# The inner units of the last expert stage, assigned to partitions in runs of ten

### Which function is being tuned?

```python
h = xf @ W_router + b_router
Sm = jax.nn.softmax(h, axis=-1)
G_ek, idx_ek = jax.lax.top_k(Sm.T, k)
tokens = xf[idx_ek]
tok_g = tokens.reshape(NUM_GROUPS, GROUP_SIZE, k, H)
up = jnp.einsum('gjkh,ghf->gjkf', tok_g, W_up) + b_up[:, None, None, :]
act = jax.nn.silu(up).reshape(E, k, D_FF)
Eout = jnp.einsum('ekf,efh->ekh', act, W_down) + b_down[:, None, :]
weighted = G_ek[..., None] * Eout
y = jnp.zeros((bs, H), dtype=x.dtype).at[idx_ek.reshape(-1)].add(weighted.reshape(-1, H))
```

### Which lines change?

In a block m of the first 1280 inner units, partition p held unit 128 m + p; now it holds unit 10 p + m. The down matrix is read so that a partition gets ten neighbouring rows of 2 KB, in one run of 20 KB; the up matrix is loaded as before, and its columns are picked with a step of ten floats (40 bytes) when TensorE loads them as weights. The up biases of the ten blocks are loaded straight into their place, in runs of ten floats, instead of being loaded as rows and turned by TensorE. The last 85 units and the bias row stay as they were.

```diff
+        def by_runs(w):
+            return w.rearrange("(p c) n -> p c n", c=FM - 1)
+
+        def up_columns(u, c, m):
+            if m == FM - 1:
+                return WU[u][:, c, F - FR:F]
+            return WU[u][:, c, 0:F - FR].rearrange("p (n r) -> p r n", r=FM - 1)[:, m, :]
...
-            sp.dma_start(w[:, m0:whole, :], rows_of(Wd[e, 128 * m0:128 * whole, :])).then_inc(*sem.up(16))
+            sp.dma_start(w[:, m0:whole, :], by_runs(Wd[e, 0:F - FR, :])[:, m0:whole, :]).then_inc(*sem.up(16))
...
-            sp.dma_start(bur, bu[:, 0:F - FR].rearrange("g (m p) -> g m p", p=128)).then_inc(*lb.up(16))
+            sp.dma_start(buT.rearrange("p (g m) -> p g m", m=FM - 1),
+                         bu[:, 0:F - FR].rearrange("g (p m) -> p g m", m=FM - 1)).then_inc(*lb.up(16))
...
-            pe.transpose(g.PS[:, 4, 0:NG * (FM - 1)], bur, g.ident[0:NG * (FM - 1), 0:NG * (FM - 1)])
...
-                    ins = pe.matmul(g.PS[0:rows[m], m % 4, 0:SG], WU[i % 2][:, c, m * 128:m * 128 + rows[m]],
+                    ins = pe.matmul(g.PS[0:rows[m], m % 4, 0:SG], up_columns(i % 2, c, m),
                                     xgT[:, c, :], start=(c == 0), stop=(c == KC - 1))
...
-            dve.tensor_copy(buT, g.PS[:, 4, 0:NG * (FM - 1)]).then_inc(*b_in.up())
```

More of the change, by code:

```diff
@@ L2652, in last_layers @@
         free = WU[1][:].rearrange("p a b -> p (a b)")[:, NT * D:]
-        bur, bul = free[0:NG * (FM - 1), 0:128], free[0:NG, 128:128 + FR]
+        bul = free[0:NG, 0:FR]
         nw, nl, nb = KC * NE, NT * NE, NG * (FM - 1)
@@ L2903, in pe_program @@
             rt.pe_slots()
-            pe.wait_ge(*b_in.at(2))
+            pe.wait_ge(*b_in.at(1))
             pe_tokens(0)
@@ L2923, in act_program @@
             rt.act_softmax()
-            act.wait_ge(*b_in.at(2))
+            act.wait_ge(*lb.at(32))
+            act.wait_ge(*b_in.at(1))
             act.wait_ge(*ones_row.at(2))
```

### Where does the old version spend its time?

One profiled execution on the slowest core, in us unless ns is written; L12 is line 12 of the kernel. 1 busy time (PEld: TensorE's weight loads), 2 busy tenths in 40 slices (PEclk: granted clock), 3 DMA queues, 4 the chain that ended last, 5 costly groups with the idle time before them and its releaser, 6 DMA issues. The chain is left out here.

```text
span 2920.8 us, 31294 instructions
## 1 busy us (share of the span) xinstructions
PE 2458.3 (84%) x10763; PEld 1564.8 (54%) x10763; DVE 1615.5 (55%) x3786; ACT 827.6 (28%) x1857; POOL 587.5 (20%) x563
## 2 busy tenths in 40 slices
PE   3899947999956888887395899999999889959787
PEld 1355446999944777774362355444554434536343
DVE  9999353132424888886325899554893363531010
ACT  0155011111112666664121366203660210111010
POOL 0000065455303444440102000000000101012211
PEclk9999957999977998988598999999999899979898
DMA  4000363776724555560635455212441522359997
GB/s 135 0 1 28 120 186 106 256 234 216 259 74 127 147 146 137 148 133 0 205 109 186 153 169 172 101 62 91 160 165 44 181 98 82 125 187 348 342 355 241
DMA packets 194922, 440.29 MB, mean 151 GB/s; under 512 B 24507, under 2 KB 44715, under 8 KB 194286
## 3 DMA queue, kind: packets, MB, share of 16 engines
q1 hardware_dynamic: 156958, 344.67, 35.4%
q0 software_dynamic: 37808, 93.63, 12.3%
HBM read 394.14 MB, written 43.87 MB: 150 GB/s over the span
## 5 line engine op out<-in xcount | busy, mean ns | idle before, releaser
L2132 PE MATMUL psum<-x_res,HH 125*128 125x512 f32 (+1 forms) x960 | 351.7, 525 | 20.6 <-DVE x_res L2322 20.6
L2132 PEld LDWEIGHTS psum<-x_res,HH 125*128 125x128 f32 x960 | 181.3, 193 | 180.2 <-issue 156.2
L1109 POOL DMA_INDIRECT recd<-edge_records,edge_slots x160 | 195.2, 1220 | 292.3 <-issue 285.6
L1476 POOL DMA_INDIRECT hg<-HT,srcidx x196 | 191.1, 975 | 287.8 <-PE psum L1597 153.6
L1638 ACT ACTIVATE hg<-hg,ex 128x129 f32<-128x129 f32 x784 | 235.2, 389 | 1.6
L1597 PE MATMUL psum<-hg,Dh 128*125 128x258 f32 x784 | 219.9, 442 | 3.4 <-ACT hg L1638 1.9
L2122 PE MATMUL psum<-W,XO 128*125 128x512 f32 x480 | 207.4, 593 | 0.0
L1597 PEld LDWEIGHTS psum<-hg,Dh 128*125 128x125 f32 x784 | 168.4, 220 | 40.4 <-issue 2.6
L1143 PE MATMUL psum<-xgT,w 128*128 128x187 f32 x1024 | 171.0, 326 | 4.1 <-DMA w<-in_L_ffn_w 4.1
L1143 PEld LDWEIGHTS psum<-xgT,w 128*128 128x128 f32 x1024 | 164.5, 192 | 8.8 <-DMA w<-in_L_ffn_w 6.2
L1152 PE MATMUL psum<-sums_room,w 128*128 128x187 f32 x1024 | 166.1, 322 | 0.0
(11 more groups left out here) (535 smaller groups left out, 4007.0 us busy)
## 6 DMA issues: line engine op xcount, KB each, us to landing
w<-in_L_ffn_w SPq DMA_DIRECT2D x64, 1024.0 KB, 15.1
wd<-in_L_ffn_W_down SPq DMA_DIRECT2D x24, 2560.0 KB
MK<-CT SPq DMA_DIRECT2D x80, 625.0 KB
wu<-in_L_ffn_W_up SPq DMA_DIRECT2D x8, 2730.0 KB, 16.8
wd_ahead<-in_L_ffn_W_down SPq DMA_DIRECT2D x6, 2560.0 KB
rows<-ROWS POOLq DMA_DIRECT2D x24, 625.0 KB, 7.3
w<-in_L_ffn_W SPq DMA_DIRECT2D x18, 512.0 KB
t<-in_L_ffn_tv_W SPq DMA_DIRECT2D x16, 512.0 KB
```

The lines of the kernel that those rows point to most:

```text
L1109: pool.indirect_dma_start(out=g.recd, out_offset=bass.IndirectOffsetOnAxis(ap=g.posi[:, c:c + 1], axis=0), in_=g.E8[:, c, :], in_offset=No ...
L1476: pool.indirect_dma_start(out=hg[j % RING][:, c, :], out_offset=None, in_=g.HT, in_offset=bass.IndirectOffsetOnAxis(ap=g.srcidx[:, j * CH ...
L2132: return pe.matmul(flat[:, at:at + x1 - x0], HH[:, k, h * DH + c * 128:h * DH + c * 128 + 128], z[n % 4][:, x0:x1], start=(k == 0 and i < ...
```

### What were the times without the change?

| what | value |
|---|---|
| time, median of 3 | 2932.91 us |
| time of the profiled execution | 2922.75 us |
| its span | 2920.8 us |
| mean granted TensorE clock | 0.911 of full speed |
| TensorE matmul busy, whole span | 2458.3 us (84%) |
| TensorE matmul busy, 2640 to 2684 us | 43.00 of 44 us, clock 1.00, 347 GB/s |
| the same, 2684 to 2725 us | 33.56 of 41 us, clock 0.93, 346 GB/s |
| the same, 2768 to 2811 us | 34.41 of 43 us, clock 0.90, 350 GB/s |
| the same, 2852 to 2885 us | 32.86 of 33 us, clock 0.94, 347 GB/s |

### What happened to the run time?

The kernel now needs 0.55% more time.

The changed kernel takes 2946.67 us (median of 10 runs, 2943.0 to 2957.31) against 2932.76 us for the kernel before (median of 10, 2923.48 to 2935.77): 13.9 us slower, ratio 1.0055 with a 95% interval of 1.004 to 1.0071.

What follows compares the result with a forecast made beforehand. Weight transfers were taken to bind the stage, with TensorE the other bound. The smaller saving, of up to 37 us and 42 us, less waits at the last matrices, was about 30 us: 2903 us forecast, range 2888 to 2945.

Steps and rivals of the forecast that it cites:

- I expect it to stay hidden: Up product: a strided weight load, 193 ns, was to stay hidden behind a 301 ns matmul, so the step costs nothing.
- The strongest other way that I had named: Strided up-weight load costs double: phases 11.87 to some 23.7 us, kernel ends about 2998 us; chance of slower overall 0.23.
- The bound of the transfers: Weight transfers bind from about 2640 us; 20 KB down runs lift 325 GB/s to 399, ending up to 37 us sooner.
- TensorE's own bound: After 2660.61 us, up phases, down pairs and token turns sum to 203 us, ending at 2864, 42 us earlier.
- the biases would not matter: Up biases loaded straight into place: one transpose and one copy saved, counted as nothing.

### Why was the prediction wrong?

**The main cause.** The kernel became 13.9 us slower because TensorE loads the up weights with a step of 40 bytes. Such a load no longer hides behind the 156-column matmul beside it, and an up phase, the up product of one group of experts, takes 19.47 us in place of 11.87. With only this step put into the kernel before, it took 2951.33 us (ratio 1.0065, 1.0043 to 1.0087), and the expert stage, from the first turn of token rows to the end, took the same 337.8 us as with the whole change, against 320.6 before. With only this step taken out of the changed kernel, it took 2919.39 us (ratio 0.9957, 0.9942 to 0.9973).

**The step that failed: "I expect it to stay hidden".** The prediction put the price of the strided load at nothing. I had set a weight load of 193 ns beside a matmul of 301 ns and read 108 ns of slack out of it. Neither number is a pace, since records of one engine overlap. The pace of the up phase is 11.87 us / 88 = 135 ns for a load with its matmul, and a load at full price has a pace of 230 ns ((19.47 - 1.08) / 80, where 1.08 us are the eight loads of the last block at 135 ns). So the step costs 95 ns at each of 80 loads, 7.6 us a phase. The recorded load grew by 129 ns, from 193 to 322, more than even the 108 ns that I had read as slack. How far below 135 ns the load without a step lies no trace shows, as the matmul hides it.

**What the price follows.** Not the fact of a step, and not its length: with 8 bytes the phase took 11.88 us, with 12 bytes 15.31, with 16, 20 and 40 bytes 19.98, 19.02 and 19.47. A price for each 16-byte stretch of SBUF that a load touches fits all of it to within 3% (four elements touch two stretches with a step of 8 bytes, three with 12, four from 16 on). The Trainium skill, SBUF — State Buffer, section Door 1: The DMA port swizzle, states the same mechanism: lines of 16 bytes, full rate with at least two accesses to a line. By that rule the traces agree, with 11.88 us at two accesses to a line and 19 to 20 us at one. That section of the Trainium skill also says that one can stride for free over 4 fp32; read as a step of four elements this does not hold here: a step of four, 16 bytes, took 19.98 us, and a step of three 15.31; the measurement decides.

**Where 60 us went.** Seven up phases grew by 7.6 us and the first, which runs at the lower clock in part, from 13.61 to 20.04: 59.6 us more work for TensorE. The expert stage grew by 17.2. The rows of the two chains that show it, kernel before first, then the changed one (start us, us, what; up phases 1, 3 and 8, and for the kernel before the down pair ahead of the last up phase):

```profile
2603.11 13.61 PE psum L2868 x88
...
2660.61 11.87 PE psum L2868 x88
...
2852.08 11.43 PE psum L2889 x44
2863.51 11.86 PE psum L2868 x88
```

```profile
2614.65 20.04 PE psum L2876 x88
...
2686.19 19.47 PE psum L2876 x88
...
2887.23 19.46 PE psum L2876 x88
```

From the start of the first up phase to that of the third, TensorE had its down matrices in time in both kernels, and the step cost its full price: 57.5 us became 71.5, a loss of 14.0. From the third to the eighth the kernel before was held up by its transfers and took 202.9 us, 40.6 for a group; the changed kernel, at TensorE's own pace, took 201.0, 40.2 for a group. There the step cost nothing on balance. From the start of the eighth to the last matmul 43.0 us became 47.9 (2935.15 us is the end of that matmul in the changed kernel). So the loss is small because the new pace of TensorE happens to lie just where that of the transfers had been.

What the step could use up, the kernel before had lost in two ways. It waited 31.7 us for down matrices (24.1, 6.1 and 1.5 us). And around those waits the clock was granted at 1.2 GHz for some us at a time. The first and the last of the five such stretches behind the second up phase, and the sum of all five (length, TensorE busy with instructions, clock, DMA share, GB/s):

```profile
2708.94:2712.35 3.41, 3.41 (x10) 0.50 1.06 371
...
2848.89:2855.71 6.82, 3.63 (x10) 0.50 1.05 356
sum 34.12, PE 17.95; mean PE 3.59
```

TensorE worked for 17.95 us at half the clock, where its down matmuls follow one another every 0.86 us in place of 0.43, which cost half of that time, 9.0 us: 3.63 us of it make the down pair at 2852.08 us 1.8 us longer than the 9.60 us of others. In the changed kernel the clock is 1.00 from 2640 us on. Waits and clock are 40.7 of the 42.4 us by which 59.6 exceeds 17.2; the rest are small gaps.

The strongest other way that I had named, a strided load that costs double, was the right one in its mechanism. Its sum, 2998 us, was too high since it let the whole phase double to 23.7 us, where the pace went from 135 to 230 ns, and swallowed 30 us of waits, where 42 us were there to be swallowed.

**The bound of the transfers held, the rate was mis-sized.** That the stage was bound by transfers was right. I had taken 399 GB/s from a window with up weights and 325 from one with down rows, and so a gain of 23% and up to 37 us from longer runs. With the 20 KB runs alone the rate went from 348 to 353 GB/s in 40 us windows to 369 to 372, about 6%, and the kernel gained 11.3 us. So without the step, too, the 2903 us forecast would have been missed, by 16 us. The two short windows misled me, as other ones of before show (DMA view of the kernel before: 2690 to 2696 us, then 2708 to 2711, then 2714 to 2720):

```profile
DMA packets 505, 2.33 MB, mean 388 GB/s; under 512 B 35, under 2 KB 35, under 8 KB 505
...
DMA packets 579, 1.19 MB, mean 395 GB/s; under 512 B 0, under 2 KB 0, under 8 KB 579
...
DMA packets 926, 1.81 MB, mean 302 GB/s; under 512 B 94, under 2 KB 94, under 8 KB 926
```

For 3 us, with no small packet among them, down rows of 2 KB arrived at 395 GB/s, as fast as the longer up rows; from 2714 us on, with 94 packets under 512 bytes among them, at 302. These last six microseconds made half of the window that I had read as the rate of down rows. With the 20 KB runs alone the same dip shows (2762 to 2768 us, then 2738 to 2744 of that kernel):

```profile
DMA packets 170, 2.32 MB, mean 387 GB/s; under 512 B 18, under 2 KB 18, under 8 KB 61
...
DMA packets 519, 2.01 MB, mean 335 GB/s; under 512 B 84, under 2 KB 84, under 8 KB 519
```

In both kernels the windows rich in small packets have the low rates. That the token gathers and output additions, which GpSimd issues in that time, are what slows them fits these windows but was not tried by taking them away, and why runs of 20 KB still gain 6% over a whole period stays open.

**TensorE's own bound was right** as a sum, but for the step: with the runs alone an up phase took 11.87 us and two down pairs 19.04 us. It was not reached, since 18.0 us of waits for down matrices remained. It put the last matmul at 2864 us, 263.8 us after the first turn of token rows; with the 59.6 us of the step this is 323.4 us, and in the changed kernel it is 323.4 (2611.78 to 2935.15 us). That the biases would not matter fits their cost: the transpose and the copy that went took 0.24 us each, 120 us ahead of the expert stage.

### What carries over to other kernels?

Before a layout moves a step into TensorE's weights, compare the pace of the phase (its time over its number of loads) with the price of a strided load, here 230 ns for 128 float32 columns; the mean durations of overlapping records show no slack. Keep at least two float32 elements of a load in each 16 bytes: here runs of 2 units cost TensorE nothing and gave 2921.57 us, 9.1 us less than the kernel before, while runs of 10 cost 59.6 us of work for transfers that alone gain 11.3. A stage that is bound by transfers can swallow much of such a price, here 42 of 60 us, but only where TensorE was waiting or ran at the lower clock. And a rate for the whole stage is to be read from windows as long as the period of the work, not from a short one that may hold a gather.

### What did the runs show of the hardware?

A float32 weight load of 128 columns, beside a matmul of 156 columns at the full clock, has a pace of 224 to 236 ns when every element lies in a 16-byte stretch of its own (steps of 16, 20 and 40 bytes), 178 ns at four elements in three stretches (12 bytes: (15.31 - 1.08) / 80), and is hidden behind 135 ns at two in one (8 bytes). The length of the contiguous runs matters less to the transfers than I had thought: 342 to 353 GB/s with 2 KB, 354 to 361 with 4 KB, 369 to 373 with 20 KB, as means over 40 us windows in which the DMA engines were busy throughout; stretches of a few us lay between 302 and 395 GB/s, the low rates with many packets under 512 bytes among them.
